# A fused two-layer decoder on 8 cores: GpSimd's products in quarters, and every engine's turns laid anew

## The diff under test

Three things are changed. In `c_pool` each 128x2048 product is four instructions of 128x512, one for each head, and only the last sets the mark. In `h_pool` the subtraction and the product of the context go by groups of four tiles (three of 128x512 and one of 128x128); each product waits for its own subtraction. And all four strings of `TURNS` are new: the same generators are advanced in another order. On GpSimd the first sequence's context is now normalized before the second's.

```diff
     "pool":
-        "p2 q2 h1 k3 h2 p8 q8",
+        "p2 q2 h1 k1 h2 k2 p8 q8",
...
-                    mark(g, "pool", g.tensor_tensor(z.e[n % 2].rearrange("p (h d e) -> p h d e", h=4, e=CE),
-                                                    over(z.mix[:, i, 4 * j:4 * j + 4, :].unsqueeze(2), [P, 4, CD, CE]),
-                                                    over(z.pv[:, i:i + 1, :, :], [P, 4, CD, CE]), ALU.mult), f"C.prodv{n}")
+                    e = z.e[n % 2].rearrange("p (h d e) -> p h d e", h=4, e=CE)
+                    for h in range(4):
+                        m = g.tensor_tensor(e[:, h:h + 1, :, :], over(z.mix[:, i, 4 * j + h:4 * j + h + 1, :].unsqueeze(2), [P, 1, CD, CE]),
+                                            z.pv[:, i:i + 1, :, :], ALU.mult)
+                    mark(g, "pool", m, f"C.prodv{n}")
...
+            H_NORMS = [(4 * k, min(4 * k + 4, MT)) for k in range((MT + 3) // 4)]
...
-                mark(g, "pool", g.tensor_tensor(z.xn, z.xn, over(stats[:, 0, :].unsqueeze(2), [P, MT, P]), ALU.subtract), "H.xn0")
-                yield
-                g.wait_ge(*at("H.xn0"))
-                mark(g, "pool", g.tensor_tensor(z.xn, z.xn, over(stats[:, 1, :].unsqueeze(2), [P, MT, P]), ALU.mult), "H.xn")
+                for n, (a, b) in enumerate(H_NORMS):
+                    mark(g, "pool", g.tensor_tensor(z.xn[:, a:b, :], z.xn[:, a:b, :], over(stats[:, 0, a:b].unsqueeze(2), [P, b - a, P]), ALU.subtract), f"H.xn0{n}")
+                yield
+                for n, (a, b) in enumerate(H_NORMS):
+                    g.wait_ge(*at(f"H.xn0{n}"))
+                    m = g.tensor_tensor(z.xn[:, a:b, :], z.xn[:, a:b, :], over(stats[:, 1, a:b].unsqueeze(2), [P, b - a, P]), ALU.mult)
+                mark(g, "pool", m, "H.xn")
```

## What the kernel has to compute

```python
x = _layernorm(x + _L0_attn_ref(x, ...))            # A: windowed attention and 64 latents, 16 heads
x = _layernorm(x + _L0_xattn_ref(x, ctx_1024, ...)) # B: 3 rounds of slot attention over the context, with a GRU
x = _layernorm(x + _L0_ffn_ref(x, ...))             # C: attention over 16 heads whose values are mixed from 8 experts
x = _layernorm(x + _L1_attn_ref(x, ...))            # D: a state-space scan over the 256 positions
x = _layernorm(x + _L1_xattn_ref(ctx_1024, x, ...)) # E: cross attention to context and x, 8 heads
x = _layernorm(x + _L1_ffn_ref(x, ...))             # F: one of 8 experts per row
```

```python
w, sel = jax.lax.top_k(gate_v, K)
mix_v = jnp.einsum('bthk,bthke->bthe', jax.nn.sigmoid(w), jax.nn.one_hot(sel, E))
proj_v = jnp.einsum('btc,edc->bted', x, Wv)
v = jnp.einsum('bthe,bted->bhtd', mix_v, proj_v)
```

## Baseline

| what | us |
| --- | --- |
| three runs: median | 769.41 |
| three runs: lowest and highest | 754.43 and 782.94 |
| the profiled execution | 754.26 |
| its span, slowest core (5) | 752.4 |
| its span, fastest core (2) | 738.4 |
| TensorE matmuls busy, core 5 | 677.9 |
| VectorE busy, core 5 | 547.1 |
| ScalarE busy, core 5 | 375.8 |
| GpSimd busy, core 5 | 88.5 |

### Profiler output for the unedited kernel

The page is one execution under the profiler, slowest core; times in us unless marked ns, Lnnn a source line. Parts: engine busy times, 40 slices in busy tenths (PEclk is TensorE's granted clock), DMA queues, the critical chain, the costliest instruction groups (busy, mean ns, idle before and its releaser), DMA issues.

```text
span 752.4 us, 11996 instructions; the slowest of 8 cores (738.4 to 752.4 us)
## 1 busy us (share of the span) xinstructions
PE 677.9 (90%) x4480; PEld 489.6 (65%) x4480; DVE 547.1 (73%) x1233; ACT 375.8 (50%) x939; POOL 88.5 (12%) x55
## 2 busy tenths in 40 slices
PE   5998989999986758999878969999999999999996
PEld 3676777897765657798656524555557667666763
DVE  4788585876799798999899789977735544553364
ACT  1354354766682246765653245633664556366631
POOL 2003030000015650792000000000000000000000
PEclk9587599999999688999998998999999999999998
DMA  6760000000000000000000000000000000000000
GB/s 144 182 154 0 1 1 1 2 1 1 0 1 0 1 1 0 1 2 1 2 0 1 1 0 1 1 0 1 1 2 1 1 1 2 1 1 2 1 2 14
DMA packets 20918, 10.02 MB, mean 13 GB/s; under 512 B 5806, under 2 KB 20604, under 8 KB 20860
## 3 DMA queue, kind: packets, MB, share of 16 engines
q1 hardware_dynamic: 20028, 9.00, 4.9%
q10 hardware_dynamic: 832, 0.26, 0.1%
HBM read 9.00 MB, written 0.26 MB: 12 GB/s over the span
## 4 chain that ended last, share of the span: by engine, by line
PE 39%; DVE 7%; issue 2%; ACT 2%; DVEq 0%; ACTq 0%
PE ps L2016 8%; PE ps L2030 8%; PE ps L2001 7%; PE ps L1716 4%; PE ps L1964 3%; PE ps L1948 3%; DVE area L1817 1%; DVE area L2119 1%; ACT area L2230 1%; PE ps L2272 1%; DVE area L1505 1%; PE ps L2041 1%; PE ps L2292 1%; PE ps L1440 1%; PE ps L2073 0%
## 5 line engine op out<-in xcount | busy, mean ns | idle before, releaser
L2230 ACT ACTIVATE area<-ps 128x512 f32<-128x512 f32 (+1 forms) x128 | 70.1, 569 | 99.3 <-PE ps L2016 98.8
L2119 DVE CUSTOM_DVE_ANT_0 area<-ps,area 128x512 f32<-128x512 f32 (+1 forms) x128 | 81.6, 682 | 43.3 <-PE ps L2001 38.2
L1629 POOL TENSOR_TENSOR area<-area 128x2048 f32<-128x2048 f32 x16 | 72.0, 4511 | 160.4 <-ACT area L1570 112.0
L2016 PEld LDWEIGHTS ps<-ident,area 128*128 128x128 f32 (+1 forms) x480 | 52.2, 141 | 38.6 <-issue 21.7
L2016 PE MATMUL ps<-ident,area 128*128 128x128 f32 (+1 forms) x480 | 74.1, 283 | 2.3 <-ACT area L2230 1.3
L2030 PE MATMUL ps<-area 128*64 128x128 f32 (+1 forms) x960 | 73.7, 282 | 0.0
L2001 PE MATMUL ps<-area 64*128 64x512 f32 (+1 forms) x256 | 64.5, 598 | 6.1 <-DVE area L2119 5.5
L2030 PEld LDWEIGHTS ps<-area 128*64 128x64 f32 (+1 forms) x960 | 50.4, 135 | 24.9 <-issue 19.4
L2210 ACT ACTIVATE area<-area 128x1857 f32<-128x1857 f32 x32 | 58.9, 1842 | 13.4 <-DVE area L2159 13.4
L1026 PE MATMUL ps<-area 128*128 128x129 f32 (+1 forms) x312 | 42.4, 287 | 7.2 <-DVE area L1218 7.2
L1026 PEld LDWEIGHTS ps<-area 128*128 128x128 f32 (+1 forms) x312 | 41.4, 202 | 10.3 <-DVE area L1218 8.3
(11 more groups left out here) (351 smaller groups left out, 1324.5 us busy)
## 6 DMA issues: line engine op xcount, KB each, us to landing
area<-in_ctx SPq DMA_DIRECT2D x4, 768.0 KB
kvT<-in_L_ffn_Wq SPq DMA_DIRECT2D x1, 512.0 KB, 4.2
kvT<-in_L_ffn_Wk SPq DMA_DIRECT2D x1, 512.0 KB, 6.3
e_wkv<-in_L_xattn_w_kv SPq DMA_DIRECT2D x1, 512.0 KB, 5.5
f_we<-in_L_ffn_We SPq DMA_DIRECT2D x1, 512.0 KB
e_mask<-in_mask_BxS_bf SPq DMA_DIRECT2D x2, 200.1 KB, 4.1
X<-in_x ACTq DMA_DIRECT2D x2, 128.0 KB, 3.2
kvT<-in_L_ffn_Wv SPq DMA_DIRECT2D x1, 256.0 KB, 6.6
```

The lines of the kernel that those rows point to most:

```text
L1629: mark(g, "pool", g.tensor_tensor(z.e[n % 2].rearrange("p (h d e) -> p h d e", h=4, e=CE), over(z.mix[:, i, 4 * j:4 * j + 4, :].unsqueeze( ...
L2016: m = pe.transpose(ph[0:erows(t), P * (2 * (t % 2) + r):P * (2 * (t % 2) + r) + P], SE.s[n % 2][:, r, P * t:P * t + erows(t)], ident[:, :])
L2119: mark(v, "vector", v.tensor_tensor_reduce(out=z.s[n % 2][:, r, lo:hi], in0=pf[:, r, 0:hi - lo], in1=z.neg[:, lo:hi], scale=1.0, scalar=z. ...
L2230: mark(a, "scalar", a.activation(z.pT[g % E_RING][0:q, 0:len(t), :, :].rearrange("p t r q -> p (t r q)"), ph[0:q, 0:2 * P * len(t)], ACT.C ...
```

## Expected

TensorE was taken to bound most stretches, losing up to 53 us to its clock, with VectorE leading in 225 to 300 us. Terms 10 + 3 + 2 - 1.5 - 0.5 + 3 + 1 = 17 us gave 737.3 us; range 729 to 747, with rivals 721 to 765.

## Measured

Change in run time: -3.5%.

The new kernel took 728.66 us, median of 4 runs (727.05 to 729.11), against 762.32 us (754.43 to 782.94) for the kernel before on the same chip. The ratio is 0.9649, with a 95% interval of 0.9623 to 0.9676. The profiled execution of after took 727.05 us against 754.26: 27 us less.

The account below looks back on a forecast made before the run.

Parts of the forecast that it names:

- (1): First sequence's GpSimd products: quarters shorten the holds on VectorE by a net 11.4 us, of which 10 us reach the path.
- (2): Stretch of 225 to 300 us: with fewer gaps TensorE spends less time at half clock, 3 us, between 0 and 8.
- Holds that last until a whole run of four quarters ends: Sign of being wrong: VectorE, beside GpSimd's products, is not let in between quarters; no size of its own.
- (3): Early hold of L1218 beside a context normalization: TensorE's wait for it goes, 2 us, between 0 and 2.5.
- (4): Start cost of GpSimd's extra instructions, mainly in the second sequence's products: minus 1.5 us, between 0 and 7.
- (5): Kernel start: first context's bn_stats and memset now precede the queries' quarter masks on VectorE; minus 0.5 us, between 0 and 3.
- (6): Hand-over from scan to cross attention: earlier first-sequence K/V stage fills idle TensorE time; 3 us, between -4 and 8.
- (7): Early turns, 25 to 115 us: shuffled TensorE order may change its clock; 1 us, between -8 and 14.
- A: Rival for the product stage: the holds go but nothing comes of it, about 751 us; chance 0.27.
- C: Rival for 25 to 115 us: the early clock turns out well on all cores, 724 us; chance 0.20.
- B: Rival for the second sequence's products: GpSimd becomes the bound and the kernel gets slower, 771 us; chance 0.08.

Follow-up runs that it names:

- e8: Kernel before with only the feed-forward GpSimd products in quarters, context normalizations whole, old turns; 740.68 us (ratio 0.9802).
- e2: Kernel before with the new turns, GpSimd's products and normalizations left whole; 735.83 us (ratio 0.9748).
- e5: New kernel with the old turns up to the first sequence's mixing weights and the new turns behind; 738.39 and 748.0 us (ratio 0.984).
- e1: New kernel with the old turns, so quarters of products and normalizations alone; 737.79 us (ratio 0.9791).
- e9: New kernel with each feed-forward GpSimd product in eight instructions of 128x256 instead of four; 739.3 and 741.43 us (ratio 0.9812).

## Review

### Why the prediction was right, and where it was short

By its own terms, in the order of the prediction. Means over the cores, from the table.

**(1) and (2), quarters and the clock behind the holds, 10 + 3 us.** Alone (e8) they won 13.6 us in the first products. TensorE's idle time there fell from 20.9 to 12.2 us on the mean, its time at half clock from 27 to 14. Both had the right mechanism. The sum of the sizes was right, but not its parts: 8.7 us are idle time, where 10 stood, and the 13 us less at half clock are worth some 6 at the price of 0.46 found above, where 3 stood. That both edits together give 12.7 as well is luck: the prediction gave these turns nothing here, and they alone win 9.1. It took the seven weighings of the new order for a larger exposure; e2 shows a smaller one. VectorE's busy time fell from 547.1 to 531.0 us on the slowest core, within the 12 to 20 foreseen. Of the five held rows one, L1176, ends 0.15 us after its product (272.27 against 272.12) and not 0.25 to 0.3. "A hold can now last 0 to about 1.2 us" held for nearly all rows and failed for one kind: in 7 of the 56 core traces with back-to-back quarters a row lasted 5.1 to 6.4 us. The evidence I leaned on, the row that ended at 227.58 between two whole products, shows that VectorE can get in, not that it always does. "Holds that last until a whole run of four quarters ends" was listed as a sign of being wrong; it came, on two cores of eight, one of them the slowest, and cost about 3 us there (TensorE's wait of 3.4 us, and 71 us for the first products against 68.1 on cores 2, 3, 5 and 6, and 65.6 on 1 and 4; 3.8 in e5).

By the Trainium skill, page SBUF — State Buffer, section "Who interferes with whom", whoever issues first has the shared pair for the whole instruction. If the waiting instruction came next after that one, an estimate from the quarters' 1.24 us is that a hold would end within about 1.5; most rows agree, the rows of 6.43 us (five quarters) and 8.12 us (over eleven eighths) do not, and the measurement decides: those two ended 0.28 us after the last instruction of the unbroken run.

**(3) The early hold, 2 us.** Measured 3.6 us in the old turns (e8 against e1), 0.9 in the new. The term was TensorE's wait alone; in the old turns that is 0.9 of the 3.6, and the larger part, the clock in stage B, stood in no term.

**(4) Start costs, minus 1.5 us.** The second sequence's 32 quarters took 39.16 us against 37.45 from the start of the first to the end of the last whole one, 1.7 us more. A quarter is 1.22 to 1.24 us, as assumed with 1.12 + 0.1.

**(5) The start, minus 0.5 us.** No run separates it; it is inside the 4.3 us by which the first slots come sooner.

**(6) The hand-over, 3 us.** Nothing: from the second sequence's mixing weights to the end the kernels before and after need 449.9 and 450.0 us, and e5, which has only these turns, 451.0 against e1's 449.0. Stage E does start sooner, 123.2 us behind those weights on core 4 instead of 128.5. But TensorE's idle time in the whole stretch did not fall, it rose from 32 to 35 us on the mean. That was the step that failed; why the sooner start is lost again before the end stays open.

**(7) Early turns, 1 us.** Mis-sized. The first slots come 4.3 us sooner on the mean, and on the latest core 7.8 (100.3 to 92.5). Most of it is the clock: the time at half clock fell from 28 to 10 us on the mean, which at 0.46 us each is 8.3 us, and the 35 matmuls that the new order puts ahead of the first slots would account for the 4 us that are missing.

**What had no term.** Stage B. The new turns shortened it by 5 us beside the early hold (119.5 in e1, 114.4 in after), by moving 56 matmuls out of it to both sides. The prediction looked at the turns in two stretches, 25 to 115 and 375 to 460, and gave none to the 100 us between, where TensorE was busy 113 of 122 us and so bound by its own work. Not all of the 5 us is gain: the 35 matmuls that went ahead stand in a stretch that is just as full, and cost there what they save here. Those that went behind filled idle time (12.1 us of it in the first products of e1, 8.2 in after), and that stretch became no longer. Of the 9.1 us by which after is shorter than e1, the early clock is worth some 7.4 (26 us at half clock in e1, 10 in after, 0.46 each), and all else together 1.7.

The sum was 17 us: 13 for the products (measured 12.7 under both edits), 2 for stage B (8.5), 1 for the start (4.3), 3 for the hand-over (0), minus 2 for start costs (within the others). Measured: 25.5 on the mean, 27 on the slowest core. What goes beyond the forecast is stage B, by 6.5 us, and the start, by 3.3.

**The rivals.** A, the holds go and nothing comes of it: refuted by e8 and e1. The hand-over chain it pointed at is still there, in TensorE's waits of e1 (core 0, first products), as in the earlier trace rows; it was not the limit, since the idle time around it fell by 8.7 us on the mean:

```profile
PE ps L1400 <- DVE area L1546: 7.0, 6, 2.1
```
C, a good early clock on all cores: its condition nearly came true (0 to 21 us at half clock, where core 2 had 16 before), its 724 us did not. Part of the clock's gain was spent on the work moved ahead. And C rested on the reading that the cores differ by the early clock, which holds for core 5 against core 2 but not for this core of the kernel before:

```profile
core 0: 752.4 us, clock 0.925
```

It was as slow as core 5, but its first slots came at 92.9 us; with core 2's (84.8) it would still have needed 744.

B, GpSimd as the bound: not at 0.1 us a quarter. As a mechanism it is real: e9 gave GpSimd 4.6 us more in the second products, and TensorE's clock in them fell from 0.98 to 0.92. Its price, 22 us for 7 us of GpSimd, was too high: that stretch lost 5.9 us for 4.6.

### What to carry to other kernels

Cutting GpSimd's instructions shortens what VectorE waits only down to a point. Each piece costs a start (0.1 us here), and a long unbroken run of short pieces kept VectorE out to its end in 7 of 56 core traces with quarters and in all 8 with eighths; halves of 2.4 us did as well as quarters of 1.24, eighths lost 12 us. Two edits that cure the same waits do not add: measure each alone before you count both. And where one engine is full in one stage and idle in the next, count instructions per stage: what moves to the idle side costs nothing (the first products took 40 matmuls more and became no longer), what moves to another full stage is paid for there.

### What was not expected of the hardware

- One VectorE instruction with two SBUF inputs waited 6.4 us through five GpSimd instructions of 1.24 us on some cores, while on others the same instruction took 0.41. Both began at the same point of GpSimd's run, where the fifteenth quarter ends: on core 0 at 224.38 in a run from 205.74, 18.64 us into it, and on core 5, whose rows stand here, 18.63 us into it. The rows of e9 began in the middle of an eighth. So neither the point of the run nor a border between two instructions decides, and what does stays open.

```profile
217.86 0.41 DVE L1220 TENSOR_TENSOR area<-area 128x258 f32<-128x258 f32 x1
```

```profile
199.23 25.23 POOL L1633 TENSOR_TENSOR area<-area 128x512 f32<-128x512 f32 x20 [132.69 <-DVE area L1526]
```

- A semaphore wait between two GpSimd instructions cost 0.13 to 0.14 us each, against 0.1 for the start of one more instruction.
- The granted clock of the first 90 us differed between cores of one execution from 0.74 to 0.91 at the same order of work, and which core had which changed from run to run.
